# Turning attention results with a narrow matmul, and moving two small steps from ScalarE and GpSimd to VectorE

## The chip, the cores and the metric

One core of a Trainium2 chip runs the whole program. The metric is the time of one execution on the device, in microseconds (us); three executions are known for the kernel before. An engine's instructions run in order; engines wait for each other through semaphores. Engine names: TensorE (PE; PEld is its weight loading), VectorE (DVE), ScalarE (ACT), GpSimd (POOL), SyncE (SP, which issues transfers).

## What is computed

The program has four layers, each an attention or recurrence and a mixture-of-experts or gated block, on 8 batches of 512 tokens with 128 features. The change touches the attention of layers 0 and 1 alone, 16 heads of 8 features each.

```
layer 0: s0 = q0 k0^T * scale - bias + causal mask;  s1 = q1 k1^T * scale - bias + causal mask
         heads = (softmax(s0) - lamb * softmax(s1)) v          (two score maps for each head)
layer 1: s = q k^T * scale; heads = softmax(s) v                (one map, not causal)
         and the row maxima of s choose the tokens that are kept afterwards
```

## The kernel before

`attend_phase` serves both layers (`maps` is 2 in layer 0, stage `att0`, and 1 in layer 1, stage `att1`). It works in groups of four score maps (`UN = 4`): layer 0 has 64 groups of two heads, layer 1 has 32 groups of four heads. Four groups (`NB`) make one body; the first and last bodies are written out and the others run in a loop. A row of scores takes 9 stacked slices of 8 (bf16 parts of q and k), so that fp32 accuracy comes from bf16 matmuls.

For each group there are these steps.

- Pass 1 (`pass1` on PE, L683, with a mask matmul L688 in layer 0): scores with queries on partitions, into a ring of PSUM banks `pS` (`SB` of them). `extreme` on DVE (L819) reduces each bank to row maxima `mx`. This is done two groups ahead.
- The maxima are turned (`turn_maxima`, PE L694) into a bank of the same ring, `tops`. `negate` on ACT (L782) copies them with a factor -1 to `m0` and raises `s_m0`. `split` on POOL (L595, L598) cuts `m0` into three bf16 parts, and SP sends these as rows into `qs`.
- Pass 2 (`pass2`, PE L705) computes the scores with keys on partitions, the maximum already subtracted, into the ring `pX` of three banks. `expo` on ACT (L776) takes the exponential into `E`. In layer 0 `cut` on POOL (L614) zeroes what lies above the diagonal.
- `weigh` (PE L718) multiplies with the values and a column of ones (`DV` = 9 columns for each map, at partitions 0, 32, 64 and 96) and sums in `pO`. The rows between are zero.
- `results` on ACT (L788) copies `pO` to `oT`, 128 partitions by 512 queries.
- `turn_results` (PE L726) transposes `oT` in four blocks of 128 x 128 into a bank of the ring `pS`, `turned`. Of the 128 columns of each block only 4 x 9 hold results.
- `store` on DVE takes the reciprocal of the sums (L833) and scales the results (L836 in layer 1; L842 and L844 in layer 0, L842 into `o1`). In layer 0 `joined` on POOL (L620) adds `o1` to `heads`.

The order is written by hand: within a group, step `s` runs over the `NP2` cells of pass 2 (10 in layer 0, 16 in layer 1). In PE's step s come pass 1 of a cell of group g+2, then pass 2 of cell s+1, then what `WEIGHS` names. `SEQ` gives the order in which pass 1's cells, `tops` and `turned` take the banks of `pS`. In layer 0, `turn_results(g-1)` stands in step 6, ahead of cell 7 of pass 1; the last `weigh` of group g-1 stands in step 2. ACT's step s is `expo(s)`, and after it `negate` where s is 1 and `results(g-1)` where s is `RESULTS` (3 in layer 0, 2 in layer 1). `vacant` is PE's wait for a bank: on `s_m0` behind `tops`, on `s_o1` or `s_st` behind `turned`, on `s_mx` otherwise.

Of the kernel before, what the change touches and what calls it, by code (L numbers as in the profile page):

```python
# [8 lines left out]
P = 128  # L9
D = 128  # L10
B, T = 8, 512
NT = B * T // P
QT = T // P
EPS = 1e-5

ALU = mybir.AluOpType
ACT = mybir.ActivationFunctionType
# [248 lines left out]
NH, DH = 16, 8  # L266
# [197 lines left out]
def attend_phase(nc, R, name, maps, arr, vtok, heads, lamb=None, negmax=None, aside=None):  # L464
# [13 lines left out]
    if causal:  # L478
        CELLS = [((0, 1, 2, 3), 0), ((0, 1), 1), ((0,), 2), ((2, 3), 1), ((1,), 2), ((0,), 3), ((2,), 2), ((3,), 2), ((1,), 3), ((2,), 3), ((3,), 3)]
        PLAN = ((0, 1),) + tuple((c,) for c in range(2, 11))  # L480
        XCELLS = [((x, 0),) for x in range(UN)] + [((x, 1), (x, 3)) for x in range(UN)] + [((x, 2), (x + 1, 2)) for x in range(0, UN, 2)]
        ORDER = (0, 1, 3, 2)
        WEIGHS = {7: (0,), 12: (1, 3, 2)}
        SEQ = (0, 1, "tops", 2, 3, 4, 5, 6, "turned", 7, 8, 9, 10)
        RESULTS, STORES = 3, {0: (0,), 1: (1,)}
        SB, XB = 4, 3
        NE = len(XCELLS)
    else:
        CELLS = [((x, x), j) for x in range(UN) for j in range(0, QT, 2)]
        PLAN = tuple((s // 2,) if s % 2 == 0 else () for s in range(16))  # L490
        XCELLS = [((x, kt),) for kt in range(QT) for x in range(UN)]
        ORDER = (0, 1, 2, 3)
        WEIGHS = {4: (0,), 8: (1,), 12: (2,), 16: (3,)}
        SEQ = (0, "tops", 1, 2, 3, "turned", 4, 5, 6, 7)
        RESULTS, STORES = 2, {0: (0, 1)}
        SB, XB = 2, 3
        NE = 8
# [10 lines left out]
        last = [max(q for q in range(k - NB * per, k) if of[q % (NB * per)] == of[k]) - k for k in range(NB * per)]  # L508
        return of, last

    ROUND, NEGATE = len(SEQ), 1
    TOPS, TURNED = (SEQ[SEQ.index(k) + 1] for k in ("tops", "turned"))
    bank1 = lambda h, what: (h * ROUND + SEQ.index(what)) % SB
    BANK2, LAST2 = ring(NP2, XB)
    with phase(nc, name) as p:
# [32 lines left out]
        w1 = lambda j: (j + 1) * P if causal else T  # L548
        of = lambda at, per, h, k: at(NB * per, per * h + k)
        tops = lambda h: pS[:IT, bank1(h + 1, "tops"), :P]  # L550
        turned = lambda g: pS[:, bank1(g + 3, "turned"), :T]

        with nc.Block() as block:
            @block.sync
# [28 lines left out]
            def _(pool):  # L583
# [29 lines left out]
                    pool.nop(nofuse=True)  # L613
                    nc.gpsimd.affine_select(own, own, [[1, P]] if many == 1 else [[0, many], [1, P]], ALU.is_ge, 0.0, base=0, channel_multiplier=-1).then_inc(s_cut, 1)  # L614

                def joined(at, i, g):
                    dst = heads[:, bass.ds((i * NB + g) * GH * QT, GH * QT), :].rearrange("p (x j) d -> p x j d", j=QT)
                    pool.wait_ge(s_o1, of(at, 3, g, 3))
                    pool.nop(nofuse=True)
                    nc.gpsimd.tensor_tensor(dst, dst, o1[:, :, :, :], ALU.add).then_inc(s_st, 1)  # L620

                def body(i, first, last):
                    at = At(pool, i)
                    if first:
                        split(at, 0, True)
                        if causal:
                            values(at, i, 0, True)
                    for g in range(NB):
                        more = not (last and g + 1 >= NB)
                        if not causal:  # L630
                            values(at, i, g, first and g < 2)
                            if more:
                                split(at, g + 1, first and g + 1 < 2)
                            if aside is not None:
                                aside[0](pool, at, i, g, first)
                            continue
                        for c in range(NP2):
                            cut(at, g, c)
                            if c == 1 and more:
                                split(at, g + 1, first and g + 1 < 2)  # L640
                            if c == 6 and more:
                                values(at, i, g + 1, first and g + 1 < 2)
                            if c == 8 and not (first and g == 0):
                                joined(at, i, g - 1)

                    if last and causal:
                        joined(at, i, NB - 1)

                run_bodies(pool, COUNT, body)

# [1 line left out]
            def _(pe):  # L652
# [69 lines left out]
                def turn_results(at, g, first, last):  # L722
                    pe.wait_ge(s_oT, of(at, 1, g, 1))
                    vacant(at, g + 3, "turned", first, last)
                    for j in range(QT):
                        ins = nc.tensor.transpose(turned(g)[:, j * P:(j + 1) * P], oT[:, g % 2, j * P:(j + 1) * P], R.ident[:, :])  # L726
                    ins.then_inc(s_tr, 1)

                def body(i, first, last):
# [34 lines left out]
            @block.scalar  # L764
            def _(act):
                def expo(at, g, c, first):
                    x, kt = XCELLS[c][0]
                    if c == 0:
                        act.wait_ge(s_vs, of(at, 1, g, 1))
                    act.wait_ge(s_p2, of(at, NP2, g, c + 1))  # L770
                    if x == 0 and not (first and g == 0 and c < NE):
                        old = c - NE
                        held = max(ORDER.index(k) for _, k in XCELLS[old % NP2])
                        act.wait_ge(s_pv, of(at, QT, g, old // NP2 * QT + held + 1))
                    gain_of = x // maps
                    nc.scalar.activation(E[:, c % NE], pX[:, BANK2[(g * NP2 + c) % (NB * NP2)]], ACT.Exp, scale=gs[:, g % 2, gain_of:gain_of + 1]).then_inc(s_e, 1)  # L776

                def negate(at, h, early):
                    act.wait_ge(s_mt, of(at, 1, h, 1))
                    if not early:  # L780
                        act.wait_ge(s_mp, of(at, 1, h, 0))
                    nc.scalar.activation(m0[:, 0], tops(h), ACT.Copy, scale=-1.0).then_inc(s_m0, 1)  # L782

                def results(at, g, early):
                    act.wait_ge(s_pv, of(at, QT, g, QT))
                    if not early:
                        act.wait_ge(s_tr, of(at, 1, g, -1))
                    nc.scalar.activation(oT[:, g % 2], pO[:, :], ACT.Copy).then_inc(s_oT, 1)  # L788

                def body(i, first, last):  # L790
                    at = At(act, i)
                    if first:
                        negate(at, 0, True)
                    for g in range(NB):
                        for s in range(NP2):
                            expo(at, g, s, first)
                            if s == NEGATE and not (last and g + 1 >= NB):
                                negate(at, g + 1, False)
                            if s == RESULTS and not (first and g == 0):
                                results(at, g - 1, first and g < 3)  # L800
                    if last:
                        results(at, NB - 1, False)

                run_bodies(act, COUNT, body)

            @block.vector
            def _(dve):
# [10 lines left out]
                        dst = mx[:, h % NB, xs[0] * QT + j:xs[0] * QT + j + 2]  # L818
                    V.reduce_max(dst, src, AX.X).then_inc(s_mx, 1)  # L819

                def keep_negated(at, i, h):
                    dve.wait_ge(s_mx, of(at, NP1, h, NP1))
                    V.tensor_scalar(negmax[:, bass.ds((i * NB + h) * IT, IT)], mx[:, h % NB], -DH ** -0.5, None, ALU.mult)

                def store(at, i, g, k, early):

# [2 lines left out]
                    dst = heads[:, bass.ds((i * NB + g) * GH * QT, GH * QT), :].rearrange("p (x j) d -> p x j d", j=QT)  # L829
                    shape = [P, GH, QT, DH]  # L830
                    if k == 0:
                        dve.wait_ge(s_tr, of(at, 1, g, 1))
                        V.reciprocal(rz[:, :, :].rearrange("p j x -> p x j"), res[:, :, :, DH]).then_inc(s_rz, 1)  # L833
                    elif k == 1 and maps == 1:
# [1 line left out]
                        V.tensor_tensor(dst, res[:, :, :, :DH], inv.broadcast_to(shape), ALU.mult).then_inc(s_st, 1)  # L836
                    elif k == 1:
                        dve.wait_ge(s_rz, of(at, 1, g, 1))
                        if not early:
                            dve.wait_ge(s_st, of(at, 1, g, 0))  # L840
                        for x in range(GH):
                            V.scalar_tensor_tensor(out=o1[:, x], in0=res[:, 2 * x + 1, :, :DH], scalar=lamb[:, 0:1],  # L842
                                                   in1=inv[:, 2 * x + 1].broadcast_to(shape[:1] + shape[2:]), op0=ALU.mult, op1=ALU.mult).then_inc(s_o1, 1)
                        V.tensor_tensor(dst, res[:, 0::2, :, :DH], inv[:, 0::2].broadcast_to(shape), ALU.mult).then_inc(s_o1, 1)  # L844

                def body(i, first, last):
                    at = At(dve, i)
                    if first:
                        for c in range(NP1):
                            extreme(at, 0, c)  # L850
                        for c in range(NP1):
                            if c == TOPS and negmax is not None:
                                keep_negated(at, i, 0)
                            extreme(at, 1, c)
                    for g in range(NB):
                        for s in range(NP2):
                            for c in PLAN[s]:
                                if c == TOPS and negmax is not None and not (last and g + 1 >= NB):
                                    keep_negated(at, i, g + 1)
                                for k in STORES.get(c - TURNED, ()):  # L860
                                    if not (first and g == 0):
                                        store(at, i, g - 1, k, first and g == 1)
# [2 lines left out]
                            if aside is not None and s % 2:  # L865
                                aside[1](dve, at, i, g * NP2 // 2 + s // 2)
                    if last:
                        for k in range(2):
                            store(at, i, NB - 1, k, False)

                run_bodies(dve, COUNT, body)
# [2789 lines left out]
```

## Time and profile before

| | us |
|---|---|
| three executions | 3889.89, 3892.36, 3892.38; median 3892.36 |
| the profiled execution, its own time | 3892.36 |
| its span, first to last instruction | 3890.6 |
| stage att0 (scores of layer 0 to its last store) | 127 to 694 |
| stage att1 | 1255 to 1697 |
| mean granted TensorE clock of the whole span | 0.914 of 2.4 GHz |

The time outside the span is 1.8 us. Busy shares of the whole span mix some thirty stages, so only the views of the two stages bear on this change. Times in the rows are us from the start of the span, and one group of att0 is 8.45 us.

### The profile page before, as it was taken

The page shows a single profiled execution, that of the slowest core. Times are in us where ns is not written, and L with a number is a line of the kernel's source. Part 1 is how long each engine was busy: PE and PEld are TensorE (multiplying, and loading weights), DVE is VectorE, ACT ScalarE, POOL GpSimd, SP SyncE. Part 2 cuts the span into 40 slices and gives each one's busy share as a digit, 9 for nine tenths or more (in the row PEclk, how much of TensorE's full clock was granted, in tenths as well). Part 3 has the DMA queues.
Part 4 walks back from the last instruction along what each step waited for, and adds up shares of the span by engine and source line. Part 5 has one row for each costly group of instructions (what it writes and reads, how often), then busy time and mean ns, then how long its engine had stood idle before and what let it go on. Part 6 is the DMA issues. An engine that isn't in the chain of part 4 may idle for free. (4 is left out here: it accounts for less than half of the span.)

```text
span 3890.6 us, 87408 instructions
## 1 busy us (share of the span) xinstructions
PE 3398.7 (87%) x27444; PEld 2132.3 (55%) x27444; DVE 2362.5 (61%) x5449; ACT 2032.4 (52%) x4194; POOL 1563.9 (40%) x2652
## 2 busy tenths in 40 slices
PE   4799999599976899958999957879884999999997
PEld 2355555367743222226777723579873566666665
DVE  5688887311134788866777766258356566666664
ACT  5588888433344788842333353333253555566552
POOL 0366666000010223316777726135473344444440
PEclk9799999799977999979999968887696999999999
DMA  5422222000013211107665511300024333333330
GB/s 138 97 74 68 74 68 62 1 17 12 6 34 79 51 44 48 45 12 173 159 161 156 132 56 34 92 25 3 8 48 53 121 114 114 116 117 117 118 101 22
DMA packets 199700, 289.05 MB, mean 74 GB/s; under 512 B 40938, under 2 KB 156848, under 8 KB 199108
## 3 DMA queue, kind: packets, MB, share of 16 engines
q1 hardware_dynamic: 195336, 277.15, 25.7%
q0 software_dynamic: 4096, 8.40, 1.4%
q8 instruction: 159, 2.61, 0.3%
q14 instruction: 109, 0.89, 0.1%
HBM read 234.15 MB, written 35.93 MB: 69 GB/s over the span
## 5 line engine op out<-in xcount | busy, mean ns | idle before, releaser
L819 DVE TENSOR_REDUCE att_mx<-att_pS 128x1 f32<-128x512 f32 (+4 forms) x960 | 720.4, 792 | 173.8 <-PE att_pS L688 104.2
L776 ACT ACTIVATE att_E<-att_pX,att_gs 128x512 f32<-128x512 f32 x1152 | 719.8, 680 | 147.4 <-PE att_pX L705 147.0
L1943 POOL TENSOR_TENSOR att_E<-att_E,att_rz 128x128 f32<-128x128 f32 (+3 forms) x512 | 357.5, 719 | 434.1 <-DVE att_rz L2151 434.1
L683 PE MATMUL att_pS<-arr_ks,arr_qs 72*128 72x512 bf16 (+4 forms) x1536 | 421.6, 337 | 51.3 <-DVE att_mx L819 28.5
L705 PE MATMUL att_pX<-arr_qs,arr_ks 75*128 75x512 bf16 (+4 forms) x1536 | 418.6, 328 | 6.7 <-ACT att_E L776 2.7
L1683 POOL TENSOR_TENSOR pairs_h<-pairs_m,pairs_r 128x512 f32<-128x512 f32 x272 | 345.8, 1272 | 191.4 <-DVE pairs_m L1746 182.4
L1707 PEld LDWEIGHTS pairs_po<-pairs_a,pairs_h 128*128 128x128 f32 x2176 | 286.1, 192 | 130.6 <-issue 128.2
L1728 ACT ACTIVATE pairs_r<-pairs_ph 128x512 f32<-128x512 f32 x272 | 162.4, 597 | 327.3 <-PE pairs_ph L1699 327.3
L718 PE MATMUL att_pO<-att_E,att_vs 128*9 128x512 f32 (+3 forms) x3072 | 296.8, 488 | 8.9 <-ACT att_E L776 8.4
L2082 ACT ACTIVATE att_E<-att_S,att_nm 128x128 f32<-128x128 f32 (+3 forms) x512 | 282.1, 556 | 39.8 <-DVE att_nm L2145 39.6
L1699 PE MATMUL pairs_ph<-xnT,pairs_a 128*128 128x512 f32 x544 | 281.2, 600 | 10.0 <-DMA pairs_a<-in_down_dram 10.0
L614 POOL TENSOR_SCALAR_AFFINE_SELECT att_E<-att_E 128x256 f32<-128x256 f32 (+1 forms) x640 | 227.2, 359 | 155.1 <-ACT att_E L776 148.5
L1707 PE MATMUL pairs_po<-pairs_a,pairs_h 128*128 128x128 f32 x2176 | 287.5, 275 | 0.7 <-POOL pairs_h L1683 0.7
L1746 DVE SCALAR_TENSOR_TENSOR pairs_m<-pairs_ph,pairs_c 128x512 f32<-128x512 f32 x272 | 188.0, 692 | 140.4 <-ACT pairs_r L1728 132.8
L2145 DVE CUSTOM_DVE_ANT_0 att_S<-att_pS,att_bias 128x128 f32<-128x128 f32 (+3 forms) x512 | 230.5, 487 | 67.5 <-PE att_pS L1985 62.7
L683 PEld LDWEIGHTS att_pS<-arr_ks,arr_qs 76*128 76x128 bf16 (+1 forms) x1536 | 139.5, 99 | 237.4 <-issue 100.7
L705 PEld LDWEIGHTS att_pX<-arr_qs,arr_ks 127*128 127x128 bf16 (+1 forms) x1536 | 134.3, 98 | 221.8 <-ACT att_E L776 122.3
L1325 PEld LDWEIGHTS ex_po<-ex_a,ex_h 128*128 128x128 f32 x1536 | 202.4, 192 | 92.0 <-issue 91.2
L1351 ACT ACTIVATE ex_h<-ex_ph,ex_bs 128x512 f32<-128x512 f32 x192 | 131.9, 687 | 216.0 <-PE ex_ph L1316 216.0
L1367 DVE SCALAR_TENSOR_TENSOR f<-ex_po,ex_ws,f 128x128 f32<-128x128 f32 x192 | 54.0, 344 | 279.2 <-PE ex_po L1325 279.2
L2159 DVE COPY att_WT<-att_pT 128x128 f32<-128x128 f32 (+2 forms) x384 | 178.9, 507 | 67.0 <-PE att_pT L1995 59.6
L595 POOL CAST att_mp<-att_m 16x128 bf16<-16x128 f32 x288 | 80.5, 280 | 307.9 <-ACT att_m L782 282.7
(408 smaller groups left out, 6566.2 us busy)
## 6 DMA issues: line engine op xcount, KB each, us to landing
pairs_c<-weights SPq DMA_DIRECT2D x272, 256.0 KB, 4.0
att_bias<-in_bias_dram SPq DMA_DIRECT2D x64, 896.0 KB, 4.5
parts<-proj_part SPq DMA_DIRECT2D x144, 128.0 KB, 2.3
att_xb<-xnT SPq DMA_DIRECT2D x64, 256.0 KB, 2.7
arr_qs<-parts SPq DMA_DIRECT2D x192, 64.0 KB
arr_ks<-parts SPq DMA_DIRECT2D x192, 64.0 KB
att_w<-in_w3a_dram SPq DMA_DIRECT2D x64, 192.0 KB, 2.4
arr_qs<-parts SPq DMA_DIRECT2D x96, 96.0 KB
```

The lines of the kernel that those rows point to most:

```text
L614: nc.gpsimd.affine_select(own, own, [[1, P]] if many == 1 else [[0, many], [1, P]], ALU.is_ge, 0.0, base=0, channel_multiplier=-1).then_in ...
L683: ins = nc.tensor.matmul(pS[:, bank, n * w:(n + 1) * w], qs[:K1, u, x, q * P:(q + 1) * P], ks[:K1, u, x, :w], start=(n == 0 or not causal) ...
L705: ins = nc.tensor.matmul(pX[:, bank, o:o + w], ks[:, g % NB, x, kt * P:(kt + 1) * P], qs[:, g % NB, x, q0(kt):], start=(n == 0), stop=True ...
L718: ins = nc.tensor.matmul(pO[32 * x:32 * x + DV, q0(kt):], vs[:, g % 2, x // maps, kt], E[:, cell_of[x, kt] % NE, o:o + w], start=(kt == OR ...
L776: nc.scalar.activation(E[:, c % NE], pX[:, BANK2[(g * NP2 + c) % (NB * NP2)]], ACT.Exp, scale=gs[:, g % 2, gain_of:gain_of + 1]).then_inc( ...
L819: V.reduce_max(dst, src, AX.X).then_inc(s_mx, 1)
L1683: nc.gpsimd.tensor_tensor(h[:, g % RING], m[:, g % RING], r[:, g % RING], ALU.mult).then_inc(s_h, 1)
L1699: nc.tensor.matmul(ph[:, g % RING], a[:, v, 0], R.xnT[:, b * T:(b + 1) * T], start=True, stop=True).then_inc(s_up, 1)
L1707: ins = nc.tensor.matmul(po[:, g % RING, q * P:(q + 1) * P], h[:, g % RING, q * P:(q + 1) * P], a[:, v, 1], start=True, stop=True)
L1943: nc.gpsimd.tensor_tensor(E[:, k, :width(j)], E[:, k, :width(j)], rz[:, u, k:k + 1].broadcast_to([P, width(j)]), ALU.mult).then_inc(s_n, 1)
L2082: nc.scalar.activation(E[:, k, :width(j)], S[:, r % RING, :width(j)], ACT.Exp, bias=nm[:, u, k:k + 1], scale=-1.0, accum_out=Z[:, u, k:k + ...
L2145: nc.vector.tensor_tensor_reduce(out=S[:, r % RING, :w_], in0=pS[:, r // 2 % 2, h, :w_], in1=bias[:, u, off:off + w_], scale=-1.0 / DW, sc ...
```

## The change

`negate` goes from ACT to DVE, in both stages, as a `tensor_scalar` with the factor -1 ahead of the pass 1 cell that follows `tops`, joined with the storing of `negmax` in layer 1. `joined` goes from POOL to DVE, in layer 0, as the third part of `store` (`k == 2`), one cell after the scaling. `turn_results` no longer uses `transpose` with the 128-column identity: it is an ordinary fp32 matmul, with the same block of `oT` as weights and 4 x 9 chosen columns of the identity as the moving operand, so that `turned` is 4 x 36 columns wide where it was 4 x 128. `RESULTS` of layer 0 becomes 4: `results` follows `expo(4)` in place of `expo(3)`.

```diff
-        RESULTS, STORES = 3, {0: (0,), 1: (1,)}
+        RESULTS, STORES = 4, {0: (0,), 1: (1,), 2: (2,)}
...
-        turned = lambda g: pS[:, bank1(g + 3, "turned"), :T]
+        turned = lambda g: pS[:, bank1(g + 3, "turned"), :QT * UN * DV]
...
-                def joined(at, i, g):
-                    dst = heads[:, bass.ds((i * NB + g) * GH * QT, GH * QT), :].rearrange("p (x j) d -> p x j d", j=QT)
-                    pool.wait_ge(s_o1, of(at, 3, g, 3))
-                    pool.nop(nofuse=True)
-                    nc.gpsimd.tensor_tensor(dst, dst, o1[:, :, :, :], ALU.add).then_inc(s_st, 1)
...
                     vacant(at, g + 3, "turned", first, last)
+                    mine = R.ident[:, :].rearrange("p (x w) -> p x w", x=UN)[:, :, :DV]
                     for j in range(QT):
-                        ins = nc.tensor.transpose(turned(g)[:, j * P:(j + 1) * P], oT[:, g % 2, j * P:(j + 1) * P], R.ident[:, :])
+                        ins = nc.tensor.matmul(turned(g)[:, j * UN * DV:(j + 1) * UN * DV].rearrange("p (x w) -> p x w", x=UN), oT[:, g % 2, j * P:(j + 1) * P], mine,
+                                               start=True, stop=True)
                     ins.then_inc(s_tr, 1)
...
-                def negate(at, h, early):
-                    act.wait_ge(s_mt, of(at, 1, h, 1))
-                    if not early:
-                        act.wait_ge(s_mp, of(at, 1, h, 0))
-                    nc.scalar.activation(m0[:, 0], tops(h), ACT.Copy, scale=-1.0).then_inc(s_m0, 1)
...
-                            if s == NEGATE and not (last and g + 1 >= NB):
-                                negate(at, g + 1, False)
...
+                def negate(at, i, h, early):
+
+                    if negmax is not None:
+                        dve.wait_ge(s_mx, of(at, NP1, h, NP1))
+                        V.tensor_scalar(negmax[:, bass.ds((i * NB + h) * IT, IT)], mx[:, h % NB], -DH ** -0.5, None, ALU.mult)
+                    dve.wait_ge(s_mt, of(at, 1, h, 1))
+                    if not early:
+                        dve.wait_ge(s_mp, of(at, 1, h, 0))
+                    dve.nop(nofuse=True)
+                    V.tensor_scalar(m0[:, 0], tops(h), -1.0, None, ALU.mult).then_inc(s_m0, 1)
...
                     if k == 0:
+                        if not early:
+                            dve.wait_ge(s_st, of(at, 1, g, 0))
...
-                        if not early:
-                            dve.wait_ge(s_st, of(at, 1, g, 0))
...
+                    elif maps == 2:
+                        dve.wait_ge(s_o1, of(at, 3, g, 3))
+                        V.tensor_tensor(dst, dst, o1[:, :, :, :], ALU.add).then_inc(s_st, 1)
```

## Rows read from the trace of the kernel before

**Rows 1.** Stretches inside att0 and att1: busy us of each engine, clock, DMA

```profile
core 0: us, PE busy (x) PEld busy (x) DVE busy (x) ACT busy (x) POOL busy (x), PEclk, DMA share, GB/s
200.00:600.00 400.00, 399.59 (x3780) 218.03 (x3773) 329.58 (x708) 321.71 (x567) 268.70 (x849) 1.00 0.28 71
1300.00:1650.00 350.00, 326.59 (x1842) 98.12 (x1840) 292.81 (x469) 283.86 (x482) 108.01 (x308) 1.00 0.18 47
```

**Rows 2.** PE in one group of att0, in order of time: start, us, instructions

```profile
408.21 0.61 PE L718 MATMUL att_pO<-att_E,att_vs 128*9 128x256 f32 x8
408.99 0.38 PE L705 MATMUL att_pX<-arr_qs,arr_ks 127*128 127x384 bf16 x2
409.93 0.38 PE L705 MATMUL att_pX<-arr_qs,arr_ks 127*128 127x384 bf16 x2
410.15 0.61 PE L726 MATMUL att_pS<-ident,att_oT 128*128 128x128 f32 x4
410.60 0.33 PE L683 MATMUL att_pS<-arr_ks,arr_qs 76*128 76x384 bf16 x1
```

**Rows 3.** PE weight loads beside them

```profile
410.10 0.42 PEld L726 LDWEIGHTS att_pS<-ident,att_oT 128*128 128x128 f32 x4
```

**Rows 4.** ACT in the same group and about the next one's maxima

```profile
408.89 0.60 ACT L788 ACTIVATE att_oT<-att_pO 128x512 f32<-128x512 f32 x1 [0.57 <-PE att_pO L718]
409.49 3.01 ACT L776 ACTIVATE att_E<-att_pX,att_gs 128x512 f32<-128x512 f32 x5
```

**Rows 5.** One line's instructions: counts, duration ns min/median/max

```profile
L392 PE MATMUL proj_pm<-proj_kblk,proj_qf x64: 254/374/374, 1181.6 to 1243.2; 128*128 128x16 f32 x64
L726 PEld LDWEIGHTS att_pS<-ident,att_oT x384: 137/140/145, 163.5 to 1696.5; 128*128 128x128 f32 x192
L1707 PEld LDWEIGHTS pairs_po<-pairs_a,pairs_h x2176: 186/192/338, 1762.0 to 2244.2; 128*128 128x128 f32 x198
```

**Rows 6.** PE and its weight loads at L392, a narrow fp32 matmul at full clock

```profile
1190.93 1.04 PE L392 MATMUL proj_pm<-proj_kblk,proj_qf 128*128 128x16 f32 x8 [1.20 <-DVE proj_kblk L453]
1191.81 1.10 PE L376 MATMUL proj_ps<-xnT,pre_w 128*128 x2
...
1190.90 0.97 PEld L392 LDWEIGHTS proj_pm<-proj_kblk,proj_qf 128*128 128x128 f32 x8 [1.41 <-issue]
```

**Rows 7.** DVE in the same group of att0

```profile
409.19 1.65 DVE L819 TENSOR_REDUCE att_mx<-att_pS 128x1 f32<-128x384 f32 x3 [1.00 <-PE att_pS L688]
411.81 0.21 DVE L844 TENSOR_TENSOR heads<-att_pS,att_rz 128x64 f32 x1
411.94 0.68 DVE L819 TENSOR_REDUCE att_mx<-att_pS 128x1 f32<-128x512 f32 x1
413.09 3.55 DVE L819 TENSOR_REDUCE att_mx<-att_pS 128x1 f32<-128x512 f32 x6 [0.47 <-PE att_pS L688]
```

**Rows 8.** ACT in one group of att1

```profile
1462.62 0.27 ACT L782 ACTIVATE att_m<-att_pS 16x128 f32<-16x128 f32 x1 [0.43 <-PE att_pS L694]
1462.79 0.66 ACT L776 ACTIVATE att_E<-att_pX,att_gs 128x512 f32<-128x512 f32 x1
1463.36 0.57 ACT L788 ACTIVATE att_oT<-att_pO 128x512 f32<-128x512 f32 x1
1463.83 1.80 ACT L776 ACTIVATE att_E<-att_pX,att_gs 128x512 f32<-128x512 f32 x3
1465.96 1.92 ACT L776 ACTIVATE att_E<-att_pX,att_gs 128x512 f32<-128x512 f32 x3 [0.32 <-PE att_pX L705]
```

**Rows 9.** PE in that group

```profile
1462.08 0.39 PE L705 MATMUL att_pX<-arr_qs,arr_ks 75*128 75x512 bf16 x1
...
1463.85 0.38 PE L705 MATMUL att_pX<-arr_qs,arr_ks 75*128 75x512 bf16 x1
1464.55 1.05 PE L718 MATMUL att_pO<-att_E,att_vs 128*9 128x512 f32 x8 [0.32 <-ACT att_E L776]
1465.53 0.39 PE L705 MATMUL att_pX<-arr_qs,arr_ks 75*128 75x512 bf16 x1
...
1466.62 0.60 PE L726 MATMUL att_pS<-ident,att_oT 128*128 128x128 f32 x4
1467.67 0.39 PE L683 MATMUL att_pS<-arr_ks,arr_qs 72*128 72x512 bf16 x1 [0.45 <-DVE att_mx L819]
```

**Rows 10.** DVE in that group

```profile
1462.40 0.17 DVE L823 TENSOR_SCALAR negmax<-att_mx 128x16 f32 x1
1463.18 2.36 DVE L819 TENSOR_REDUCE att_mx<-att_pS 128x2 f32<-128x1024 f32 x2 [0.62 <-PE att_pS L683]
1466.39 1.23 DVE L819 TENSOR_REDUCE att_mx<-att_pS 128x2 f32<-128x1024 f32 x1 [0.85 <-PE att_pS L683]
```

More of the change, by code:

```diff
@@ L509, in ring @@
         return of, last
-    ROUND, NEGATE = len(SEQ), 1
+    ROUND = len(SEQ)
     TOPS, TURNED = (SEQ[SEQ.index(k) + 1] for k in ("tops", "turned"))
@@ L642, in body @@
                                 values(at, i, g + 1, first and g + 1 < 2)
[L643 to L647, printed above, removed]
                 run_bodies(pool, COUNT, body)
@@ L791, in body @@
                     at = At(act, i)
-                    if first:
-                        negate(at, 0, True)
                     for g in range(NB):
@@ L819, in extreme @@
                     V.reduce_max(dst, src, AX.X).then_inc(s_mx, 1)
-                def keep_negated(at, i, h):
-                    dve.wait_ge(s_mx, of(at, NP1, h, NP1))
-                    V.tensor_scalar(negmax[:, bass.ds((i * NB + h) * IT, IT)], mx[:, h % NB], -DH ** -0.5, None, ALU.mult)
+                def negate(at, i, h, early):
[7 more added lines that the diff above has]
+                    V.tensor_scalar(m0[:, 0], tops(h), -1.0, None, ALU.mult).then_inc(s_m0, 1)
                 def store(at, i, g, k, early):
@@ L851, in body @@
                         for c in range(NP1):
-                            if c == TOPS and negmax is not None:
-                                keep_negated(at, i, 0)
+                            if c == TOPS:
+                                negate(at, i, 0, True)
                             extreme(at, 1, c)
@@ L857, in body @@
                             for c in PLAN[s]:
-                                if c == TOPS and negmax is not None and not (last and g + 1 >= NB):
-                                    keep_negated(at, i, g + 1)
+                                if c == TOPS and not (last and g + 1 >= NB):
+                                    negate(at, i, g + 1, False)
                                 for k in STORES.get(c - TURNED, ()):
@@ L867, in body @@
                     if last:
-                        for k in range(2):
+                        for k in range(3):
                             store(at, i, NB - 1, k, False)
```

## The prediction

> **What bounds the kernel now.** I read the page first, found that its shares mix some thirty stages, and then asked for the two stretches that lie wholly inside the stages touched. The reader should see one thing in [rows 1]: in att0, PE is busy 399.59 of 400 us at full clock (2.4 GHz), while DVE has 329.58, ACT 321.71 and POOL 268.70. In att1 nothing is full: PE 326.59 of 350, DVE 292.81, ACT 283.86.
>
> Busy time of PE overlaps itself, so I went on to its order of time [rows 2]. The four transposes start at 410.15 and last 0.61 us together. The next matmul starts at 410.60, 0.45 us behind the first of them, before the last has ended. Each thus holds PE for about 0.11 us, with no hole behind it. A microsecond added to PE's own stream in att0 is a microsecond added to the kernel, 64 times (64 groups); one taken from ACT, DVE or POOL there is worth nothing as long as none of them becomes late.
>
> **The narrow matmul.** It is the same data and the same weights, but two things differ. A transpose leaves one record of each kind per call: L726 has 384 for 96 groups x 4 [rows 5]. An fp32 matmul leaves two: L392 has 64 for 8 batches x 4 calls [rows 5], and here eight records for four calls [rows 6]. Each record of such a matmul loads 128 x 128 fp32 weights again, at 192 ns each (L1707) against 140 ns in the transpose [rows 5]. The moving columns fall from 128 to 36, but the row nearest to the new form, L392, has all of that already: full fp32 weights and only 16 moving columns. At full clock its eight records take 1.04 us, and one alone about 0.26 (254 is the shortest), so they start (1.04 - 0.26) / 7 = 0.11 us apart [rows 5, 6]. That is no faster than the transposes with 128 columns: the load sets the pace, not the columns. So four calls go from 4 x 0.11 to 8 x 0.11 us. In detail: from the first start to that of the next line is 1191.81 - 1190.93 = 0.88 us in [rows 6] against 0.45 in [rows 2], so +0.43 us a group. The bounds: below, PE gains if the narrow stream hid its loads (first rival); above, 8 x 0.19 - 0.45 = +1.1 us, if each load of 192 ns ran alone. I take 0.43, from the nearest row.
>
> The Trainium skill (Perfetto Trace Analysis, section Transposes) says that a logical transpose should use the transpose operation and not a standard matmul, since it skips arithmetic. By that rule this edit is a loss; by the rows it is one of 0.43 us a group, and they agree.
>
> **RESULTS 3 to 4.** This looks like a shift into idle time: ACT sat idle for 0.57 us ahead of the copy, waiting for the last `weigh` [rows 4]. Follow instead who waits for the copy. Now: copy at 408.89 to 409.49 [rows 4], and the weights of the transposes are loaded at 410.10 [rows 3], so there is 0.6 us of room. After the change `expo(4)` comes first, and needs cell 4 of pass 2, which PE issues behind the `weigh` and ends at 408.99 + 0.38 = 409.37 [rows 2]. ACT starts 0.04 us behind such an end (1465.53 + 0.39 against 1465.96) [rows 8, 9]. The copy follows one exponential later, and these start (3.01 - 0.68) / 4 = 0.58 us apart (0.68 or so is one of them) [rows 4]. Then it lasts 0.60 us. It ends at 409.37 + 0.04 + 0.58 + 0.60 = 410.59, and PE could go on at about 410.65, where it was there at 410.10. PE stands for 0.55 us, with cells 7 to 10 of pass 1, pass 2 and the next `weigh` queued behind it; ACT and DVE have nothing else to do meanwhile, so the stall comes each group. Its bounds are 0 (the room is larger than I read) and 0.65. I take 0.53, since the first load was partly hidden before.
>
> Together 0.43 + 0.53 = 0.96 us for each of 63 groups and 0.45 for the last, whose copy stands outside the loop: +61 us.
>
> **What DVE takes over.** The negation of 16 x 128 is 0.17 to 0.27 us by the nearest rows (L823 on DVE, L782 on ACT) [rows 8, 10]. In att0 DVE waits 1.00 us for PE behind the cells of pass 1 that follow it [rows 7], and its order has it wait for the transpose of the maxima just before the next cell's bank, which PE fills later anyway. The addition of 128 x 64 is some 0.2 us (L844) and falls into the 0.47 us idle ahead of cell 9 [rows 7]. Each costs nothing; without the cover, 64 x 0.4 = 26 us. POOL loses the addition, and ACT the negation: in att0 they free only idle engines. The split waits for the negation at the same place as before, and the three transfers behind it keep several us.
>
> **att1.** Here the negation held ACT. It waited 0.43 us for the maxima with nothing else to do, then `expo(2)` began at 1462.79 although PE had ended cell 2 at 1462.47 [rows 8, 9]. The copy and `expo(3)` (from 1463.83) follow, and PE waits for that one: it ended its pass 2 stream by about 1464.1 and its `weigh` begins at 1464.55, after 0.32 us idle [rows 9]. Without the negation `expo(2)` begins at 1462.51, 0.28 us earlier, and the rest with it. DVE's negation fits in the 0.62 us in which it waits [rows 10]. DVE too waits for PE before its next cells (0.85 us) [rows 10], so the whole chain moves: I take 0.25 x 31 = -8 us, bounds -0.32 x 31 = -10 and 0. The longer turn costs nothing here: behind the transposes PE stands 0.45 us by the view (1466.62 + 0.60 to 1467.67), and from the end of their streaming, 1466.62 + 0.45, it is 0.6 us, as it waits for DVE's maxima [rows 9]; 0.43 fits in, narrowly. If it did not, +0.43 x 31 = +13.
>
> **Sum.** 3892.4 + 61 - 8 = 3945. The profiled execution has the median's own time, so no correction is needed.
>
> **Rivals.**
>
> 1. The narrow matmul is paid by its columns. Four transposes of 128 columns take 4 x 0.11 us [rows 2]; if the time goes by columns, eight records of 36 take 8 x 0.11 x 36 / 128 = 0.25 us in place of 0.45, so -0.2 x 64 = -13 us, if also the copy is not late; with -8 in att1 that gives 3871. Against it stands L392, with fewer columns and 0.11 us each [rows 6]. Deciding point: a start-to-start under 0.056 us. The Trainium skill (TensorE: Matmul & The Clock Gate, section Back-to-back issue gap) has some 60 cycles, 25 ns, for 1 to 64 columns and speaks for this; the rows contradict it where each matmul has its own full weights. Chance 6%.
> 2. The copy isn't late, because the room before the turn is larger than read; only the load is paid: 64 x 0.43 - 8 = +20, so 3912. For it: 0.6 us of room, read from one group. Chance 15%. With the stall alone and a free matmul it would be 63 x 0.53 - 8 = +25, 3917; chance 8%.
> 3. Everything as forecast, but att1 also pays: the turn sticks out, or DVE is late. +61 + 13 = 3966, or to 3975 with some of DVE's work in att0 seen. Chance 14%.
> 4. Nothing moves, gains and losses cancel within 0.2%. Chance 3%.
>
> **The numbers.** 54% for 3930 to 3960, around 3945. The range of 80% goes from rival 2 (3908) to rival 3 (3968). Within 0.2% is 8 us, which is about what a measurement of this kernel can tell. Faster 6%, same 3%, slower 91%.
>
> **What would show it.** In the changed kernel a group of att0 should last 9.4 us instead of 8.45. L726's successor should have eight records a group, starting 0.11 us apart, and in att0 its first load should wait for ACT's copy about 0.5 us. PE's busy share in att0 should fall below 96% while the time grows. In att1 a group should be about 0.25 us shorter, `weigh` should wait less, and the wait of ACT for the turned maxima should be gone. DVE's negation and addition should appear with idle time around them. I am wrong if the records stand much closer than 0.11 us, or if PE never waits for `att_oT` in att0.

## The result, and the profile after

The changed kernel takes 3957.41 us (median; 3954.57 to 3964.82), the kernel before 3891.12 on the same occasions: a ratio of 1.0174 with the 95% interval [1.0156, 1.0192]. It is slower by 66 us. Forecast were 3945 us, in a range of 3908 to 3968, with 91% for slower.

Stage by stage, from the first to the last scaling of results that DVE does in each stage (a row of the line in each trace; the two numbers behind the durations are the first and last start). First the kernel before:

```profile
L844 DVE TENSOR_TENSOR heads<-att_pS,att_rz x64: 211/214/216, 165.2 to 693.5; 128x64 f32 x56, 128x64 f32<-128x64 f32 x8
L836 DVE TENSOR_TENSOR heads<-att_pS,att_rz x32: 290/292/293, 1297.2 to 1697.2; 128x128 f32 x24, 128x128 f32<-128x128 f32 x8
```

And the same two lines of the changed kernel, which have other numbers there:

```profile
L832 DVE TENSOR_TENSOR heads<-att_pS,att_rz x64: 212/215/217, 167.9 to 764.1; 128x64 f32 x56, 128x64 f32<-128x64 f32 x8
L826 DVE TENSOR_TENSOR heads<-att_pS,att_rz x32: 291/292/293, 1364.8 to 1761.9; 128x128 f32 x24, 128x128 f32<-128x128 f32 x8
```

Stage att0 grew from 528.3 to 596.2 us (+67.9), att1 shrank from 400.0 to 397.1 (-2.9). Their sum, +65.0, agrees with the difference of the medians (66.3; by the interval 61 to 75). The profiled execution itself took 3965.53 us, some 8 us above that median; the excess lies in stages behind att1 that the change does not touch (2193.4 us of span behind att1's last scaling before, 2201.9 after).

The stretches that answer to [rows 1]:

```profile
200.00:600.00 400.00, 379.89 (x3514) 210.93 (x3512) 303.87 (x712) 279.97 (x460) 231.32 (x712) 1.00 0.25 63
1370.00:1700.00 330.00, 320.12 (x1856) 107.24 (x1853) 285.09 (x480) 269.04 (x434) 102.50 (x289) 1.00 0.18 48
```

In att0, PE is no longer busy all the time: 379.89 of 400 us, in place of 399.59. So part of the loss is work that PE has now, and part is time in which it stands. Its order of time in one group, and the weight loads, answer to [rows 2, 3]:

```profile
440.49 0.61 PE L707 MATMUL att_pO<-att_E,att_vs 128*9 128x256 f32 x8
441.27 0.38 PE L694 MATMUL att_pX<-arr_qs,arr_ks 127*128 127x384 bf16 x2
442.21 0.38 PE L694 MATMUL att_pX<-arr_qs,arr_ks 127*128 127x384 bf16 x2
443.07 1.08 PE L716 MATMUL att_pS<-ident,att_oT 128*128 128x36 f32 x8 [0.48 <-ACT att_oT L773]
443.98 0.33 PE L672 MATMUL att_pS<-arr_ks,arr_qs 76*128 76x384 bf16 x1
```

```profile
443.06 0.97 PEld L716 LDWEIGHTS att_pS<-ident,att_oT 128*128 128x128 f32 x8 [0.75 <-DVE att_mx L800]
```

ACT in that group, for [rows 4]:

```profile
441.77 0.69 ACT L767 ACTIVATE att_E<-att_pX,att_gs 128x512 f32<-128x512 f32 x1 [1.30 <-PE att_pX L694]
442.35 0.59 ACT L773 ACTIVATE att_oT<-att_pO 128x512 f32<-128x512 f32 x1
```

There are both parts. The turn has eight records, from 443.07 to the next line's 443.98: 0.91 us, where it was 0.45. And it begins 0.86 us behind the start of the last pair of pass 2 (442.21) where before it was 0.22 (409.93 to 410.15 in [rows 2]): it is 0.64 us later. (The view counts 0.48 us of it as idle, from the end of that pair at 442.59.) Together 1.10 us. The turn waits for two things, the copy in `oT` and a free bank, and the view of the weight load names DVE's maxima, which free the bank. They had been ready for long: the bank last held cell 3 of pass 1, whose maxima are the second of the two that end at 440.65 in the first line below. The matmul's own line names the right one, the copy of ACT, which ends at 442.94, 0.12 us ahead of the load.

DVE in that group, for [rows 7]:

```profile
439.51 1.14 DVE L800 TENSOR_REDUCE att_mx<-att_pS 128x1 f32<-128x384 f32 x2
...
444.25 0.26 DVE L823 RECIPROCAL att_rz<-att_pS 128x16 f32<-128x16 f32 x1 [1.13 <-PE att_pS L716]
445.93 0.21 DVE L835 TENSOR_TENSOR heads<-heads,att_o 128x64 f32 x1
446.48 2.49 DVE L800 TENSOR_REDUCE att_mx<-att_pS 128x1 f32<-128x512 f32 x4 [0.34 <-PE att_pS L677]
448.88 0.27 DVE L811 TENSOR_SCALAR att_m<-att_pS 16x128 f32<-16x128 f32 x1
```

DVE waits 1.13 us for PE ahead of the reciprocal and 0.34 us behind the addition (0.21 us): it follows, it does not lead.

### The profile page after: what moved, and what is told of

It reads as the page before. It is cut to its first block and busy times, and to the rows that moved or that the text cites. A ratio compares the mean times of both kernels' runs of the same rounds, so it can differ in the third digit from the quotient of the medians.

```text
span 3963.8 us, 88127 instructions
## 1 busy us (share of the span) xinstructions
PE 3464.4 (87%) x27828; PEld 2186.4 (55%) x27828; DVE 2386.8 (60%) x5609; ACT 2023.3 (51%) x4098; POOL 1556.0 (39%) x2588
## 5 line engine op out<-in xcount | busy, mean ns | idle before, releaser
L767 ACT ACTIVATE att_E<-att_pX,att_gs 128x512 f32<-128x512 f32 x1152 | 729.0, 687 | 290.2 <-PE att_pX L694 289.8
L1307 PE MATMUL ex_ph<-xnT,ex_a 128*128 128x512 f32 x384 | 198.2, 599 | 5.4 <-DMA ex_a<-in_w_dram 5.4
```

## The experiments

Times are medians. The kernel before took 3893.3 us beside e1 to e3, 3892.1 beside e6 to e9 and 3891.9 beside e10. "A group" is the time between two copies of ACT (`results`) in the middle of att0: in the changed kernel they start at 432.79, 442.35 and 451.92, so 9.56 us apart. Stages are measured as above, from the first to the last scaling:

| kernel | att0, us | att0 over 63 | att1, us |
|---|---|---|---|
| before | 528.3 | 8.39 | 400.0 |
| changed | 596.2 | 9.46 | 397.1 |
| e3: the two moves alone | 527.8 | 8.38 | 395.8 |
| e1: changed, copy early again | 555.1 | 8.81 | 397.0 |
| e2: changed, transposes back | 568.6 | 9.03 | 396.4 |
| e6: e1 with a wide matmul | 561.8 | 8.92 | 397.3 |
| e8: e3 with smaller transposes | 524.2 | 8.32 | 395.9 |
| e9: e2, copy one step later still | 603.7 | 9.58 | 396.3 |
| e7: e2, turn two cells later | 599.2 | 9.51 | 396.1 |
| e10: e2, turn one cell later | 544.8 | 8.65 | 395.7 |

Groups are not all of one length, so an average over the stage lies somewhat below the 8.45 or 9.56 us of a pair in its middle.

**e3: only the two moves to VectorE.** The copy is early again, and the transposes are back:

```diff
-        RESULTS, STORES = 4, {0: (0,), 1: (1,), 2: (2,)}
+        RESULTS, STORES = 3, {0: (0,), 1: (1,), 2: (2,)}
...
-                        ins = nc.tensor.matmul(turned(g)[:, ...], oT[:, g % 2, j * P:(j + 1) * P], mine, start=True, stop=True)
+                        ins = nc.tensor.transpose(turned(g)[:, j * P:(j + 1) * P], oT[:, g % 2, j * P:(j + 1) * P], R.ident[:, :])
```

> Only the two moves to VectorE stay: transposes and RESULTS 3 as in the kernel before. Theory: in att0 both are hidden (8.45 us a group as before), and att1 gives what it gave in the changed kernel, some 3 us: 3888 us, ratio to before 0.999. Rival (the moves cost in att0, where a group took 1.12 us more and I had forecast 0.96): a group of att0 takes 8.6 us, 3891 + 10 - 3 = 3898 us.

Measured: 3889.23 us, ratio 0.9993 [0.9983, 1.0002]. A group of att0 is 8.45 us (copies at 440.89 and 449.34), as before, and the stage takes 527.8 us in place of 528.3.

So the moves cost nothing in att0, where DVE has room, and the rival falls. By the whole time, what they gain can't be told from no change; the traces put it in att1 (395.8 us in place of 400.0, and no more than 396.4 in any of the kernels with both moves and transposes).

**e1: the changed kernel with RESULTS 3.** The narrow matmul stays, the copy is early again.

```diff
-        RESULTS, STORES = 4, {0: (0,), 1: (1,), 2: (2,)}
+        RESULTS, STORES = 3, {0: (0,), 1: (1,), 2: (2,)}
```

> The changed kernel with the copy of the results back behind expo(3) in layer 0 (RESULTS 3); all else as changed. Theory (a load and a late copy are two separate prices): the copy is again done before PE asks for it, PE no longer waits for it in att0, and a group of att0 goes from 9.57 to about 8.92 us (8.45 plus 8 loads at 0.11 less 4 transposes at 0.11, with nothing hidden): 3957 - 0.65 x 63 = 3916 us. Rival (the late copy costs nothing by itself, the long turn alone makes PE late): stays within 5 us of 3957. Rival 2 (the narrow matmul is free and the copy is all): falls to 3887 us.

Measured: 3916.16 us, ratio 1.0057 [1.0042, 1.0073], as the first theory had it. PE has no wait ahead of the turn (0.23 us from the start of the last pair, as before), and the turn takes 441.47 - 440.61 = 0.86 us:

```profile
440.38 0.38 PE L694 MATMUL att_pX<-arr_qs,arr_ks 127*128 127x384 bf16 x2
440.61 1.03 PE L716 MATMUL att_pS<-ident,att_oT 128*128 128x36 f32 x8
441.47 0.33 PE L672 MATMUL att_pS<-arr_ks,arr_qs 76*128 76x384 bf16 x1
```

Against e3 that is 26.9 us: the price of the narrow matmul alone, 0.42 us for each of 64 groups. The stage att0 says 27.3 us.

**e2: the changed kernel with the transposes back.** RESULTS stays 4.

```diff
-                        ins = nc.tensor.matmul(turned(g)[:, ...], oT[:, g % 2, j * P:(j + 1) * P], mine, start=True, stop=True)
+                        ins = nc.tensor.transpose(turned(g)[:, j * P:(j + 1) * P], oT[:, g % 2, j * P:(j + 1) * P], R.ident[:, :])
```

> The changed kernel with the four transposes of 128 columns back in place of the narrow matmul; RESULTS stays 4, and the two small steps stay on VectorE. Theory: a group of att0 loses the 0.46 us of the doubled loads and keeps the wait for the copy (0.64 us): 9.11 us, so 3957 - 0.46 x 64 = 3928 us; att1 does not move, as the longer turn was hidden there behind DVE. Rival (a narrow matmul pays by its columns, so it is the cheaper one): 3957 + 13 = 3970 us or more.

Measured: 3931.75 us, ratio 1.0093 [1.0078, 1.0109]. The copies stand 9.14 us apart (430.53, 439.67, 448.81). PE waits where the first theory has it:

```profile
439.53 0.38 PE L694 MATMUL att_pX<-arr_qs,arr_ks 127*128 127x384 bf16 x2
440.39 0.65 PE L715 MATMUL att_pS<-ident,att_oT 128*128 128x128 f32 x4 [0.48 <-ACT att_oT L771]
440.88 0.33 PE L672 MATMUL att_pS<-arr_ks,arr_qs 76*128 76x384 bf16 x1
```

Against e3 that is 42.5 us, 0.67 for each of 63 groups: the price of the late copy alone (40.8 us by the stage att0, 0.65 each). The two prices add: 26.9 + 42.5 = 69.4 over e3, where the changed kernel is (3957.4 - 3891.1) + (3893.3 - 3889.2) = 70.4 over it. By att0 alone they are 27.3 + 40.8 = 68.1, where the changed kernel is 68.4 over e3. Both lie in PE's one stream: PE begins late, and then takes longer.

**e6: a wide fp32 matmul in place of the narrow one**, on top of e1. Do the columns set the pace?

```diff
-                        ins = nc.tensor.matmul(turned(g)[:, j * UN * DV:(j + 1) * UN * DV]..., oT[:, g % 2, j * P:(j + 1) * P], mine, start=True, stop=True)
+                        ins = nc.tensor.matmul(turned(g)[:, j * P:(j + 1) * P], oT[:, g % 2, j * P:(j + 1) * P], R.ident[:, :], start=True, stop=True)
```

> As the run with RESULTS 3 (3916 us, 8.88 us a group of att0), but the fp32 matmul of the turn moves all 128 columns of the identity, not 36. Theory (each record's load of 128 x 128 fp32 weights sets the pace of 0.11 us, the columns none of it): the records stay 0.11 us apart and only the last one's columns show, 0.08 us a group: 3916 + 0.08 x 64 = 3921 us at most. Rival (columns count too, so that the narrowing saved something in the changed kernel): 8 x 92 columns more, 0.6 us a group, 3955 us.

Measured: 3925.25 us, ratio 1.0085 [1.007, 1.01]. The turn:

```profile
442.91 1.11 PE L715 MATMUL att_pS<-ident,att_oT 128*128 128x128 f32 x8
443.86 0.33 PE L672 MATMUL att_pS<-arr_ks,arr_qs 76*128 76x384 bf16 x1
```

0.95 us with 128 columns, 0.86 with 36 (e1): cutting 92 of 128 columns saves only 0.09 us a turn, about what the expectation had put on the last record. The total is 4 us above "3921 at most", the group (8.96 us against 8.88) as expected; the rival with 3955 falls. So the columns don't set the pace. The eight weight loads take 0.97 us in both kernels. That it is they, and not a fixed step of each fp32 record, no run here tests by itself, but another stage of the kernel before, also at full clock, speaks for it: there fp32 records with the same 128 moving columns and weights of 64 columns start (0.88 - 0.27) / 11 = 0.055 us apart (0.27 is one of them).

```profile
3200.91 0.88 PE L2012 MATMUL att_pO<-att_WT,att_v 128*64 128x128 f32 x12
```

It is no clean test, since these records write to two halves of the partitions in turn.

**e8: transposes cut to the 105 used rows and columns**, on top of e3:

```diff
-                        ins = nc.tensor.transpose(turned(g)[:, j * P:(j + 1) * P], oT[:, g % 2, j * P:(j + 1) * P], R.ident[:, :])
+                        used = 32 * (UN - 1) + DV
+                        ins = nc.tensor.transpose(turned(g)[:, j * P:j * P + used], oT[:used, g % 2, j * P:(j + 1) * P], R.ident[:used, :used])
```

> The kernel with the two moves alone (3889 us, 8.453 us a group), and the transposes cut to the 105 rows and columns that can hold results (partitions 0 to 104). Theory (in the transpose mode the moving columns set the pace, 0.11 us for 128, since its load is shorter): 0.09 us each, 4 x 0.02 = 0.08 us less a group of a stage that PE fills: 3889 - 0.08 x 64 = 3884 us, the fastest of all, by little. Rival (the load sets the pace there too): 3889 us.

Measured: 3888.19 us, ratio 0.9991 [0.9982, 0.9999].

```profile
443.17 0.53 PE L716 MATMUL att_pS<-ident,att_oT 105*128 105x105 f32 x4
443.54 0.33 PE L672 MATMUL att_pS<-arr_ks,arr_qs 76*128 76x384 bf16 x1
```

The turn takes 0.37 us in place of 0.44, and copies in att0 stand 8.38 us apart (441.91 and 450.29), not 8.45. The loads did not get shorter with 105 partitions in place of 128 (a median of 142 ns, against 140 in [rows 5]):

```profile
L716 PEld LDWEIGHTS att_pS<-ident,att_oT x384: 137/142/145, 164.8 to 1691.8; 105*128 105x128 f32 x192
```

So in the transpose mode, between 128 and 105 columns, the columns do count. The stage att0 is 3.6 us shorter than in e3, where 5 was forecast. The whole time doesn't show it: against the kernel before, e8 has the ratio 0.9991 and e3 0.9993, and the two were not timed side by side. A transpose with the 36 wanted columns alone (e4) left no result, so how far this would go on is open.

**e9: RESULTS 5, with transposes.** One step of ACT more, to see whether the lateness is paid again.

```diff
-        RESULTS, STORES = 4, {0: (0,), 1: (1,), 2: (2,)}
+        RESULTS, STORES = 5, {0: (0,), 1: (1,), 2: (2,)}
```

> As the run with transposes and RESULTS 4 (3932 us, 9.14 us a group), but RESULTS 5: the copy stands one exponential later still. Theory (PE waits for the copy, which waits for the exponentials of PE's own cells): each step later adds one spacing of ACT, 0.58 us: 9.72 us a group, 3932 + 0.58 x 63 = 3968 us. Rival (a one-off shift that ACT's idle time then takes up): below 3945 us.

Measured: 3968.85 us, ratio 1.0205 [1.0191, 1.022], as the theory had it. The wait grows from 0.48 (e2) to 1.06 us, by 0.58, the spacing of ACT's exponentials:

```profile
446.36 0.66 PE L715 MATMUL att_pS<-ident,att_oT 128*128 128x128 f32 x4 [1.06 <-ACT att_oT L771]
```

**e7 and e10: the turn later, RESULTS 4, transposes.** If the late copy costs because the turn stands too close behind it, moving the turn should mend it. e7 moves it by two cells, and lets the addition follow the scaling at once:

```diff
-        RESULTS, STORES = 4, {0: (0,), 1: (1,), 2: (2,)}
+        RESULTS, STORES = 4, {0: (0,), 1: (1, 2)}
-        SEQ = (0, 1, "tops", 2, 3, 4, 5, 6, "turned", 7, 8, 9, 10)
+        SEQ = (0, 1, "tops", 2, 3, 4, 5, 6, 7, 8, "turned", 9, 10)
```

> Transposes, the two moves to VectorE, RESULTS 4 as in the changed kernel, and the turn of the results put two cells later in layer 0 (behind cell 8 of pass 1, not behind cell 6; the addition follows the scaling at once). Theory (the late copy costs only because the turn stands 0.55 us behind the old copy's end): about 0.9 us more room, the wait is gone, a group takes 8.45 us again: 3889 us. Rival (ACT's order itself is slower with RESULTS 4): keeps 9.1 us, 3930 us.

Measured: 3965.06 us, ratio 1.0189 [1.0174, 1.0204]. Both theories missed it. The wait for the copy ahead of the turn is gone, but a group is 9.67 us, since PE stands in three other places (two rows for each, PE in one group):

```profile
447.03 0.22 PE L677 MATMUL att_pS<-arr_mb 128*128 128x128 bf16 x1
447.51 0.39 PE L694 MATMUL att_pX<-arr_qs,arr_ks 127*128 127x256 bf16 x2 [0.27 <-ACT att_E L765]
...
450.53 0.38 PE L677 MATMUL att_pS<-arr_mb 128*128 128x512 bf16 x1
450.99 0.39 PE L672 MATMUL att_pS<-arr_ks,arr_qs 76*128 76x256 bf16 x2
...
451.33 0.38 PE L694 MATMUL att_pX<-arr_qs,arr_ks 127*128 127x512 bf16 x1
452.04 0.27 PE L683 MATMUL att_pS<-ident,att_mx 128*16 128x128 f32 x1 [0.33 <-DVE att_mx L798]
```

From the start of one row to the start of the next it is 0.48, 0.46 and 0.71 us; the same pairs in e2 are 0.06, 0.22 and 0.22 us apart (441.54 to 441.60, 444.12 to 444.34, 444.67 to 444.89). So PE loses 0.42 + 0.24 + 0.49 = 1.15 us, which with 0.06 for a turn of 0.50 us is the 1.22 us above e3. The first place is still the late copy: it holds up ACT's next exponential, which frees the bank of `pX` that PE wants. The other two come from the new place of the turn. DVE waits 1.46 us for it, then has the reciprocal, the scalings, the addition and the maxima in a row, and PE, at most a ring of four banks ahead, waits first for the scaling (by the view of the weight loads) and then for the maxima.

e10 moves it by one cell only, and keeps the scalings one cell apart:

```diff
-        SEQ = (0, 1, "tops", 2, 3, 4, 5, 6, "turned", 7, 8, 9, 10)
+        SEQ = (0, 1, "tops", 2, 3, 4, 5, 6, 7, "turned", 8, 9, 10)
```

> Transposes, the two moves, RESULTS 4, and the turn one cell later (behind cell 7 of pass 1), with the scalings still one cell apart each. The run with two cells later took 9.67 us a group since PE came to wait for DVE's maxima and scalings; here the big last weigh of step 7 still stands between the turn and the cell that reuses its bank, so that wait should not come. Theory (room before the turn is what the late copy lacks): PE's two cells of 0.45 us more in front of the turn take that much from the wait of 0.69 us, 0.25 us remain: 8.70 us a group, 3932 - 0.44 x 63 = 3904 us. Rival (any later place of the turn ties PE to DVE): 9.5 us a group or more, above 3950 us.

Measured: 3907.17 us, ratio 1.004 [1.0028, 1.0053]; copies 8.74 us apart (435.94 and 444.68). Over e3, 0.29 us a group are left of e2's 0.69, where 0.25 was expected:

```profile
444.98 0.38 PE L694 MATMUL att_pX<-arr_qs,arr_ks 127*128 127x384 bf16 x2
445.40 0.65 PE L715 MATMUL att_pS<-ident,att_oT 128*128 128x128 f32 x4
445.88 0.38 PE L672 MATMUL att_pS<-arr_ks,arr_qs 76*128 76x512 bf16 x1
```

The turn begins 0.42 us behind the start of the last pair, 0.20 more than without a wait, and lasts 0.48 us, 0.04 more; the rest was not traced. So the missing room was most of the price of the late copy, and RESULTS 3 gives that room for nothing.

## Why the prediction was right, and where it missed, point by point

**The bound.** PE fills att0, so what is added to its stream is added to the time: right. Both prices showed up, and added (e1, e2, e3).

**The narrow matmul.** Forecast 0.43 us a group from a line in another stage (L392); measured 0.42 by the whole time and 0.43 by att0 (e1 against e3). Within a group the turn grew from 0.44 to 0.86 us with an early copy and from 0.49 to 0.91 with a late one. That the columns do not set the pace is shown by e6; that the load does is the likely reading, by L2012 beside e6. The first rival, payment by columns, is dead for fp32 matmuls with fresh 128 x 128 weights; the transposes do pay for columns (e8), and their loads are lighter. The Trainium skill (TensorE: Matmul & The Clock Gate, section Back-to-back issue gap) has about 25 ns for 1 to 64 columns as the isolated gap, with no weight load counted; e1 shows 0.11 us with 36, where each record loads its own weights, so that figure is none for this case. The Trainium skill's advice to transpose with the transpose operation (Perfetto Trace Analysis, section Transposes) agrees with e1 against e3, where leaving it cost 26.9 us.

**RESULTS 3 to 4.** The mechanism was right: `expo(4)` needs a cell that PE makes late, the copy follows, PE stands. The size was the term that was off: 0.53 forecast, 0.64 measured as the later start of the turn (0.67 by e2 against e3, 0.65 by att0). The chain was summed with handoffs that were too short. `expo(4)` starts at 441.77, and its cell ends at 441.27 + 0.38 = 441.65: 0.12 us, where I used 0.04. And from the copy's end (442.94) to the load (443.06) it is 0.12, where I used 0.06. These 0.14 us bring the worked-out 0.55 to 0.69. The 0.02 that I then took off because the first load was partly hidden had the wrong sign: behind the wait the turn lasts 0.05 us longer (0.49 against 0.44 us, 0.91 against 0.86), and 0.64 + 0.05 is the same 0.69. In the sum, 0.11 to 0.12 us too little, 63 times, are the 7 us by which att0 came out above +61.

**The moves.** Right that they cost nothing in att0 (e3). The negation takes 269 ns on DVE, where ACT took 250.

**att1.** This step failed in size: -8 us forecast, -2.9 measured (-4.2 in e3). The mechanism was read from one group and multiplied by 31. But the groups of a body differ. In the kernel before, PE over one body (the rows in which pass 1 or `weigh` begins behind a wait):

```profile
1402.22 0.61 PE L683 MATMUL att_pS<-arr_ks,arr_qs 72*128 72x512 bf16 x2 [0.72 <-DVE att_mx L819]
...
1412.06 1.05 PE L718 MATMUL att_pO<-att_E,att_vs 128*9 128x512 f32 x8 [0.33 <-ACT att_E L776]
...
1415.18 0.61 PE L683 MATMUL att_pS<-arr_ks,arr_qs 72*128 72x512 bf16 x2 [0.45 <-DVE att_mx L819]
...
1423.47 0.60 PE L683 MATMUL att_pS<-arr_ks,arr_qs 72*128 72x512 bf16 x2 [0.43 <-DVE att_mx L819]
...
1428.22 0.61 PE L683 MATMUL att_pS<-arr_ks,arr_qs 72*128 72x512 bf16 x2 [0.45 <-DVE att_mx L819]
...
1438.36 1.05 PE L718 MATMUL att_pO<-att_E,att_vs 128*9 128x512 f32 x8 [0.29 <-ACT att_E L776]
...
1441.48 0.61 PE L683 MATMUL att_pS<-arr_ks,arr_qs 72*128 72x512 bf16 x2 [0.45 <-DVE att_mx L819]
...
1449.62 0.61 PE L683 MATMUL att_pS<-arr_ks,arr_qs 72*128 72x512 bf16 x2 [0.27 <-DVE att_mx L819]
```

Only two groups of the four have the wait for ACT (0.33 and 0.29 us). The other two wait instead for DVE's maxima behind the turn of the maxima (0.43 and 0.27). There DVE has routing work of this layer between its maxima, as in the second group, before:

```profile
1420.68 1.21 DVE L819 TENSOR_REDUCE att_mx<-att_pS 128x2 f32<-128x1024 f32 x1
1421.82 0.08 DVE L1609 MATCH_VALUE_LOAD route_sf<-route_m,route_ms 128x8 f32 x1
1421.88 0.21 DVE L1609 MATCH_REPLACE8 route_sf<-route_m,route_ms 128x64 f32<-128x64 f32 x1
...
1422.20 1.21 DVE L819 TENSOR_REDUCE att_mx<-att_pS 128x2 f32<-128x1024 f32 x1
```

The same places of PE in e3:

```profile
1400.82 0.60 PE L672 MATMUL att_pS<-arr_ks,arr_qs 72*128 72x512 bf16 x2 [0.71 <-DVE att_mx L798]
...
1413.54 0.60 PE L672 MATMUL att_pS<-arr_ks,arr_qs 72*128 72x512 bf16 x2 [0.45 <-DVE att_mx L798]
...
1421.83 0.61 PE L672 MATMUL att_pS<-arr_ks,arr_qs 72*128 72x512 bf16 x2 [0.43 <-DVE att_mx L798]
...
1426.57 0.60 PE L672 MATMUL att_pS<-arr_ks,arr_qs 72*128 72x512 bf16 x2 [0.45 <-DVE att_mx L798]
...
1439.59 0.61 PE L672 MATMUL att_pS<-arr_ks,arr_qs 72*128 72x512 bf16 x2 [0.45 <-DVE att_mx L798]
...
1447.74 0.61 PE L672 MATMUL att_pS<-arr_ks,arr_qs 72*128 72x512 bf16 x2 [0.29 <-DVE att_mx L798]
```

The waits for ACT are gone, and those for DVE stay (0.43, and 0.29 in place of 0.27). From one first row of a group to the next, the first and third group fell from 12.96 to 12.72 and from 13.26 to 13.02 us, by 0.24, which is the 0.25 forecast; the second went from 13.04 to 13.03. The fourth, measured to the next body's first row (1454.71 before, 1452.76 in e3), went from 13.23 to 13.17. So a body gains 0.55 us, and not four times 0.25; eight bodies make 4.4 us, and e3 shows 4.2. The longer turn, forecast as hidden, takes about 1 us of that back: the three kernels with an fp32 matmul have 397.0 to 397.3 us in att1, the six with the moves and transposes 395.7 to 396.4. It is far from the 13 us of the rival.

The errors had the same sign: 7 us too little in att0 and 5 us too much gain in att1. Forecast was a rise of 53 us; the two stages show 65, and the medians 66. (From 3945 to 3957 it is only 12, since the kernel before came out 1.3 us lower here than the 3892.4 of the sum.)

## What to carry to other kernels

Idle time ahead of an instruction is no room to move it back: follow its result to whoever waits for it, and measure the room there (here 0.6 us, while the copy moved back by 1.18: it starts 1.86 us behind the start of the `weigh` line, where it was 0.68). Price a matmul with fresh weights by a row that also loads such weights, and look at how many records a call makes: here narrowing the moving side of an fp32 matmul from 128 to 36 columns saved 0.09 us a turn, and leaving the transpose mode doubled the loads. Where a stage has a body of unequal groups, read the wait in each of them before multiplying.

## What was not expected of the hardware

- The handoff from PE to ACT took 0.12 us behind an idle time of 1.30 us, and 0.04 us at ACT's other waits in the same group, behind 0.22 to 0.81 us, and in [rows 8, 9] behind 0.32 us. Why was not tested. From the end of ACT's copy to PE's waiting weight load it was 0.12 us, in the changed kernel, e2, e9 and e10 alike. A summed chain needs the figure of the place that it sums.
- The same negation of 16 x 128 out of PSUM takes 269 ns on DVE and 250 on ACT, and the addition of 128 x 64 takes 217 ns on DVE and 318 on POOL: the moved work shrank by a third in one case and grew a little in the other.
